# A macaron transformer kernel: constants loaded under an attention, a norm carried through the second quantised FFN, maxima of the second unit ahead, and the last full unit as two of 256 queries

## The edit

Four things change. The late constants, now without the experts' table but with the output weights of the first attention, are loaded in the first attention after the rows of its unit 2, and its output projection waits for them. The table is loaded by itself at the start of the second quantised FFN and split into bf16 parts by GpSimd there; the stage `LoadLate` is gone. The second quantised FFN also computes the moments and the norm that the next stage needs, as the first one did before. In every attention the first 14 maxima of unit 1 run between those of unit 0 and the first tick, four of them ahead of the "rows" step of unit 0. In the full attentions the last unit becomes two units of 256 queries, whose ticks are an exponential of two pairs of heads by 256 queries each, four score products and four value products.

```diff
 EARLY = dict(ident=P, flip=P, mask_q=P, mask_k=P, qk=P, ov=P, w0T=P, b0=P, vrT=P, cT=P, gate1=E,
-             wqkv2=3 * P, bqkv2=3 * P, wo2=P, bo2=P, cos2=NT * 32, sin2=NT * 32, iota=E,
+             wqkv2=3 * P, bqkv2=3 * P, cos2=NT * 32, sin2=NT * 32, iota=E,
              ka=KD, kab=KD, kc=NK)
-LATE = dict(wqkv3=3 * P, bqkv3=3 * P, wo3=P, bo3=P, cos3=NT * 32, sin3=NT * 32,
+LATE = dict(wo2=P, bo2=P, wqkv3=3 * P, bqkv3=3 * P, wo3=P, bo3=P, cos3=NT * 32, sin3=NT * 32,
             mqkv=3 * P, mout=P, mgate=P, mgateb=P, mscale=P, n1g=P, n1b=P, n2g=P, n2b=P,
-            moeg=E, moeb=E, table=3 * H1 + P + 1)
+            moeg=E, moeb=E)
...
@@ -1237,8 +1237,9 @@
 
 
 class QuantisedFFN(Stage):
-    def __init__(self, chip, before, carry=False):
+    def __init__(self, chip, before, carry=False, table=None):
         super().__init__(chip, before)
+        self.table = table
         sig = chip.sig
         self.wi, at = chip.take(0, 3 * H2)
         wf, at = chip.take(at, 3 * H2)
@@ -1257,11 +1258,18 @@
                              lambda k: wf[:, H2 + k * P:H2 + (k + 1) * P], H2 // P, HT, si)
         self.down = sig.claim("quantised_down", NC)
         self.added = sig.claim("quantised_added", NC)
-        self.ends = [self.added[-1], self.down[-1], self.hidden.acted[-1]]
+        self.ends = [self.added[-1], self.down[-1], self.hidden.acted[-1]] + ([table.part[-1]] if table else [])
 
     def sync(self, e):
         self.fence(e)
         e.dma_start(self.wi.bitcast(I32), self.c.d["wq"]).then_inc(self.loaded.sem, 16)
+        if self.table:
+            self.table.load(e)
+
+    def gpsimd(self, e):
+        if self.table:
+            self.fence(e)
+            self.table.gpsimd(e)
...
+    LEAD, EARLY, AHEAD = 9, 4, 14
 
     def __init__(self, causal):
         self.causal = causal
-        self.units = [(g, NC - 1 - k if g % 2 else k) for g in range(NG) for k in range(NC)]
+        self.units = [(g, NC - 1 - k if g % 2 else k, 0, TPC) for g in range(NG) for k in range(NC)]
+        if not causal:
+            g, k, _, _ = self.units.pop()
+            self.units += [(g, k, 0, TPC // 2), (g, k, TPC // 2, TPC)]
         self.steps, self.slots, self.tiles, self.exps = [], 0, 0, 0
         self.later = []
-        self.exp_of, self.tile_off, self.turned = [], [], []
-        self.rows_slot, self.out_slot, self.last_max, self.last_tile = {}, {}, {}, {}
+        self.exp_of, self.tile_off, self.turned, self.value_of = [], [], [], []
+        self.n_values = 0
+        self.rows_slot, self.out_slot, self.last_max, self.last_value = {}, {}, {}, {}
         self.lay_out()
 
     def slot(self):
@@ -1705,9 +1718,9 @@
         return self.slots - 1
 
     def maxima(self, u):
-        g, k = self.units[u]
+        g, k, qa, qb = self.units[u]
         chunks = range(k + 1 if self.causal else NC)
-        steps = [(u, pp, qt, kc, par) for pp in range(2) for qt in range(TPC) for kc in chunks for par in (1, 0)]
+        steps = [(u, pp, qt, kc, par) for pp in range(2) for qt in range(qa, qb) for kc in chunks for par in (1, 0)]
         if u == 0:
             steps.sort(key=lambda step: step[3])
...
+    def halved(self, u):
+        return self.units[u][3] - self.units[u][2] < TPC
+
+    def ticks(self, u):
+        return self.keys(self.units[u][1]) * (1 if self.halved(u) else 2)
...
     def values(self, u, j, first, last, half):
+        halved = self.halved(u)
+        if halved and not half:
+            return
         self.steps.append(("values", u, j, first, last, half))
+        if half:
+            self.value_of += [self.n_values] * (2 if halved else 4)
+            self.n_values += 1
         if last and half:
-            self.last_tile[u] = first + 3
+            self.last_value[u] = self.n_values - 1
             self.steps.append(("empty", u))
             self.later.append([4, ("out", u)])
...
         for step in self.maxima(0):
             self.run(step)
+        starts = [0]
+        for u in range(len(units)):
+            starts.append(starts[-1] + self.ticks(u))
+        pending, reached, total, clock = self.maxima(1), 1, 0, 0
+        queued = [(starts[1] - self.LEAD, len(pending))]
+        for n in range(min(self.AHEAD, len(pending) - 1)):
+            if n == self.EARLY:
+                self.tick(True)
+            self.run(pending.pop(0))
+            total += 1
         self.tick(True)
-        starts = [0]
-        for _, k in units:
-            starts.append(starts[-1] + 2 * self.keys(k))
-        pending, reached, queued, total, clock = [], 0, [], 0, 0
         waiting = []
-        for u, (g, k) in enumerate(units):
+        for u, (g, k, qa, qb) in enumerate(units):
             n_keys = self.keys(k)
             for j in range(n_keys):
                 first = self.tiles
-                for pp in range(2):
+                for pp in range(2)[self.halved(u):]:
                     while reached < min(u + 2, len(units) - 1):
                         reached += 1
                         pending += self.maxima(reached)
@@ -1781,8 +1812,9 @@
                     for _ in range(n - n // 2):
                         self.run(pending.pop(0))
                     self.tick()
-                    if waiting:
-                        self.values(*waiting[0], pp)
+                    for half in range(2) if self.halved(u) else (pp,):
+                        if waiting:
+                            self.values(*waiting[0], half)
...
+                if u == 2 and self.late:
+                    e.dma_start(c.early[:, 0:LATE_N], c.d["late"]).then_inc(self.late.sem, 16)
...
+                if j == 0 and (pp == 0 or plan.halved(u)):
                     e.wait_ge(*self.m_in[u % 2][u + 1 - (u % 2)])
                 if t > 3:
                     e.wait_ge(*self.exped[plan.exp_of[t - 4]])
-                for par in range(2):
+                for part in range(2) if plan.halved(u) else ():
+                    for par in range(2):
+                        ins = e.matmul(c.bank((t + par) % 4)[:, part * CH // 2:(part + 1) * CH // 2],
+                                       KT[half(par), j // TPC, 2 * g + part, j % TPC * P:(j % TPC + 1) * P],
+                                       QR[half(par), q, 2 * g + part, qa * P:qb * P], start=True, stop=True)
+                for par in () if plan.halved(u) else range(2):
                     ins = e.matmul(c.bank((t + par) % 4)[:, off:CH], KT[half(par), j // TPC, 2 * g + pp, j % TPC * P:(j % TPC + 1) * P],
                                    QR[half(par), q, 2 * g + pp, off:CH], start=True, stop=not diag)
...
-                e.wait_ge(*self.exped[plan.exp_of[first + 3]])
-                if j == 0 and part == 0:
+                e.wait_ge(*self.exped[plan.exp_of[first + (1 if plan.halved(u) else 3)]])
+                if j == 0 and (part == 0 or plan.halved(u)):
                     e.wait_ge(*(self.copied[u - 1] if u else self.zeroed[0]))
-                for hh in range(GH if a < b else 0):
+                for hh in range(GH if plan.halved(u) else 0):
+                    rhs = self.PB[:, (first + hh % 2) % self.PBS, hh // 2 * CH // 2:(hh // 2 + 1) * CH // 2]
+                    ins = e.matmul(c.bank(4)[32 * hh:32 * hh + VW, qa * P:qb * P], c.VA[:, j, GH * g + hh, :], rhs,
+                                   start=j == 0, stop=last, tile_position=(0, 32 * hh), skip_group_check=True)
...
+                e.activation(c.EV[:, u % 2, qa * P:qb * P], c.bank(4)[:, qa * P:qb * P], ACT.Copy).then_inc(self.copied.sem, 1)
...
-class LoadLate(Stage):
-
-
-    def __init__(self, chip, before):
-        super().__init__(chip, before)
-        self.late_in = chip.sig.dma("late_in")
-        self.cleared = chip.sig.claim("table_cleared", 1)
-        self.part = chip.sig.claim("table_part", 4)
-        self.ends = [self.part[-1]]
-
-    def sync(self, e):
-        c = self.c
-        self.fence(e)
-        e.dma_start(c.early[:, 0:LATE_N], c.d["late"]).then_inc(self.late_in.sem, 16)
+class Table:
+
+
+    def __init__(self, chip):
+        self.c = chip
+        n = 3 * H1 + P + 1
+        self.whole, self.rest = (chip.arena[:, at:at + n] for at in (8192, 10240))
+        self.loaded = chip.sig.dma("table_in")
+        self.part = chip.sig.claim("table_part", 6)
+
+    def load(self, e):
+        e.dma_start(self.whole[0:96, :], self.c.d["table"]).then_inc(self.loaded.sem, 16)
 
     def gpsimd(self, e):
-        self.fence(e)
-        e.memset(self.c.tableb[:, :], 0.0).then_inc(self.cleared.sem, 1)
-
-    def vector(self, e):
-        c = self.c
-        table, parts, rest = c.lp("table", E), c.tableb, c.arena[0:E, 0:3 * H1 + P + 1]
-        self.fence(e)
-        e.wait_ge(*self.late_in[0])
-        e.wait_ge(*self.cleared[0])
-        e.tensor_copy(parts[0:E, :], table).then_inc(self.part.sem, 1)
-        e.wait_ge(*self.part[0])
-        e.tensor_tensor(rest, table, parts[0:E, :], ALU.subtract).then_inc(self.part.sem, 1)
-        e.wait_ge(*self.part[1])
```

(112 more changed lines are left out.)

## The program it belongs to

```python
x = x + 0.5 * L2_ffn(layernorm(x))     # quantised FFN: int32 weights / 127, 128 -> 384 -> 128, silu(gate) * up
x = x + L2_attn(layernorm(x))          # 16 heads of 8 channels, rotary, full softmax over 2048 keys
x = x + 0.5 * L2_ffn(layernorm(x))
x = x + 0.5 * L3_ffn(layernorm(x))     # 16 heads, full softmax, scores times 2*sigmoid(z); gate; then 8 experts
x = x + L3_attn(layernorm(x))          # 16 heads, rotary, causal
x = x + 0.5 * L3_ffn(layernorm(x))     # again 16 heads, full, and experts

scores = einsum('bhqd,bhkd->bhqk', q, k) / sqrt(8)
ctx    = einsum('bhqk,bhkd->bhqd', softmax(scores), v)
```

## Baseline

| | before |
|---|---|
| median of 3 runs | 3977.75 us (3977.45 to 3983.65) |
| profiled execution | 3981.41 us, span 3979.6 us |
| TensorE matmul busy | 3539.2 us (89%) |
| VectorE busy | 3017.5 us (76%) |
| ScalarE busy | 2283.5 us (57%) |
| GpSimd busy | 145.5 us (4%) |
| VectorE reductions of maxima (L2004), 3456 | 2099.6 us, 679 ns each; idle before them 103.9 us |
| exponentials (L1963), 1856 | 1851.0 us, 1002 ns each; idle before them 489.1 us |
| granted TensorE clock, mean | 0.922 |
| chain of waits, by engine | PE 46%, DVE 44%, ACT 4%, DMA 2% |
| load of the late constants | 2184.5 KB, 9.3 us to landing |

### One profiled run, no edit

One profiled execution on the slowest core, in us unless ns is written; L12 is line 12 of the kernel. 1 busy time (PEld: TensorE's weight loads), 2 busy tenths in 40 slices (PEclk: granted clock), 3 DMA queues, 4 the chain that ended last, 5 costly groups with the idle time before them and its releaser, 6 DMA issues.

```text
span 3979.6 us, 72173 instructions
## 1 busy us (share of the span) xinstructions
PE 3539.2 (89%) x29276; PEld 1451.9 (36%) x29276; DVE 3017.5 (76%) x6604; ACT 2283.5 (57%) x2646; POOL 145.5 (4%) x397
## 2 busy tenths in 40 slices
PE   5889889879999996799999988499997899999886
PEld 3756756612222224122222254222224222222362
DVE  5255535689999954799999656697874999999547
ACT  2222232238888882388888822158575488888721
POOL 0000000110000000100000000200001000000000
PEclk8889889869999998699999989689898799999988
DMA  0010520130000001300000000400002100000000
GB/s 29 2 51 1 113 47 1 28 96 2 2 2 2 2 2 50 96 2 2 2 2 2 2 22 1 117 2 3 2 2 77 42 2 2 2 2 2 23 1 11
DMA packets 32732, 84.57 MB, mean 21 GB/s; under 512 B 10096, under 2 KB 25232, under 8 KB 26000
## 3 DMA queue, kind: packets, MB, share of 16 engines
q1 hardware_dynamic: 32256, 78.17, 7.3%
q10 hardware_dynamic: 144, 1.79, 0.1%
HBM read 65.24 MB, written 14.70 MB: 20 GB/s over the span
## 4 chain that ended last, share of the span: by engine, by line
PE 46%; DVE 44%; ACT 4%; issue 2%; DMA 2%; SPq 1%; POOL 1%; ACTq 0%; DVEq 0%; POOLq 0%
DVE pm L2004 37%; PE ps L1939 10%; PE ps L1906 6%; PE ps L1924 4%; PE ps L964 3%; PE ps L967 3%; PE ps L2228 3%; PE ps L1043 3%; PE ps L2204 3%; ACT arena L1963 2%; SPq L1352 1%; PE ps L1227 1%; PE ps L763 1%; DVE XN L298 1%; PE ps L1593 1%
## 5 line engine op out<-in xcount | busy, mean ns | idle before, releaser
L2004 DVE TENSOR_REDUCE pm<-ps 128x1 f32<-128x512 f32 x3456 | 2099.6, 679 | 103.9 <-PE ps L1906 99.2
L1963 ACT ACTIVATE arena<-ps 128x1024 f32<-128x1024 f32 (+3 forms) x1856 | 1851.0, 1002 | 489.1 <-PE ps L1924 342.8
L1906 PE MATMUL ps<-arena 64*128 64x512 bf16 (+2 forms) x3712 | 1296.2, 399 | 63.4 <-DMA arena<-parts_dram 39.5
L1939 PE MATMUL ps<-arena,VA 128*16 128x256 f32 (+1 forms) x14592 | 1142.0, 385 | 44.1 <-ACT EV L1983 25.5
L1924 PE MATMUL ps<-arena 64*128 64x512 bf16 (+1 forms) x3712 | 1054.8, 380 | 27.4 <-DMA arena<-m_dram 26.0
L1906 PEld LDWEIGHTS ps<-arena 64*128 64x128 bf16 x3712 | 331.0, 93 | 1132.3 <-DVE pm L2004 890.8
L1939 PEld LDWEIGHTS ps<-arena,VA 128*16 128x16 f32 x14592 | 240.7, 94 | 533.4 <-ACT arena L1963 422.6
L1924 PEld LDWEIGHTS ps<-arena 64*128 64x128 bf16 x3712 | 196.2, 94 | 125.1 <-issue 83.9
L983 ACT ACTIVATE EV<-ps 128x512 f32<-128x512 f32 x128 | 76.3, 598 | 203.5 <-PE ps L964 203.5
L995 DVE TENSOR_TENSOR arena<-EV,ps 128x512 f32<-128x512 f32 x128 | 87.8, 686 | 125.5 <-PE ps L967 120.9
L964 PE MATMUL ps<-XNT,arena 128*128 128x512 f32 x304 | 161.5, 614 | 2.3 <-DVE arena L1271 1.5
(11 more groups left out here) (269 smaller groups left out, 2663.6 us busy)
## 6 DMA issues: line engine op xcount, KB each, us to landing
arena<-parts_dram SPq DMA_DIRECT2D x192, 128.0 KB, 2.9
parts_dram<-parts SPq DMA_DIRECT2D x32, 384.0 KB, 3.0
arena<-k_dram SPq DMA_DIRECT2D x20, 528.0 KB, 11.1
arena<-in_pad SPq DMA_DIRECT2D x16, 512.0 KB, 7.8
parts<-k_dram SPq DMA_DIRECT2D x8, 528.0 KB, 6.3
arena<-in_w SPq DMA_DIRECT2D x4, 1024.0 KB, 5.9
early<-in_late SPq DMA_DIRECT2D x1, 2184.5 KB, 9.3
VA<-k_dram SPq DMA_DIRECT2D x4, 528.0 KB, 7.1
```

Source lines behind the costliest of these rows:

```text
L1906: ins = e.matmul(bank[:, 0:w], QR[half(par), q, 2 * g + pp, qt * P:(qt + 1) * P], KT[half(par), kc, 2 * g + pp, 0:w], start=True, stop=True)
L1939: ins = e.matmul(c.bank(4)[32 * hh:32 * hh + VW, a:b], c.VA[:, j, GH * g + hh, :], self.PB[:, (first + hh) % self.PBS, a:b], start=j == 0 ...
L1963: e.activation(self.PB[:, s:s + 2, offs[0]:CH], c.bank(t % 4, 2).rearrange("p (a t) -> p a t", a=2)[:, :, offs[0]:CH], ACT.Exp, scale=self ...
L2004: e.tensor_reduce(top, bank, AX, ALU.max).then_inc(self.emptied_v.sem, 1)
```

## A guess before measuring

VectorE's maxima were taken to bound the full attentions' middles, and ScalarE's exponentials the ticks after the last maximum. Gains of 17 + 24 + 7 + 0 = 48 us led from 3977.75 to about 3930 us, range 3914 to 3945 us.

## Timing with the edit

New time over old: 0.9909, so faster.

The changed kernel takes 3943.54 us (median of 4 runs, 3943.37 to 3945.05), against 3979.38 us for the kernel before in the same comparison: a ratio of 0.9909 (95% interval 0.9893 to 0.9924), 35.8 us less. The forecast was 3930 us, 48 us less. The traces differ by 38.0 us (3979.6 to 3941.6), and the table puts them side by side, each stretch from one landmark to the next.

A forecast was written before the change was run, and what follows sets the result against it.

The forecast's parts named there:

- Full attentions: At each full attention's start, fourteen maxima of the second unit fill VectorE's wait: 8 us, three times, 24 us.
- The split last unit: At the full attentions' ends, 32 maxima moved out of 16 ticks can win 3 us, taken back elsewhere: counted zero.
- The gap behind the FFN: Between the second quantised FFN and the next projection, moving load, table and norm takes off 17 of 19.4 us.
- The causal attention: At its start, 14 of 32 maxima holding back the second exponential go ahead, bringing about 7 us.
- The rival to slower: At attention ends, half units bind TensorE, lower its clock; early maxima delay first scores: about 3990 us, chance 0.01.

## Review

### Why the prediction was right in direction and 12 us too large

**The main cause.** The kernel fell from 3979.38 to 3943.54 us because 14 maxima of the second unit now run while the first unit's maxima travel to the query rows, and because the late constants no longer load between the FFN and the projections. With the maxima ahead taken away alone, the kernel took 3973.15 us, and its three full attentions 683.1 to 683.8 us in place of 675.7 to 675.9: 22.7 us, where the traces of the kernel before and the changed one differ by 38.0 us. The causal attention took 4.95 us more without them. The load, the table and the norm behind the FFN gave 16.5 us (57.65 to 41.19). At the head of that FFN 6.3 us were given back. The changed time lies 1.5 us inside the forecast range of 3914 to 3945 us, and some luck is in that: 2.0 us of the fall lie in the launch before the first attention, where nothing shows that the change won them.

**Full attentions: forecast 24 us, measured 22.7.** The step was 14 maxima, at 0.607 us of VectorE's time each, 8.5 us in all, moved out of its busy middle into its pause, less half a microsecond of delay. It held, with 7.4 to 7.9 us each. The delay was larger: the first exponential of the first attention comes 8.71 us after the join of the maxima in place of 7.43 (856.57 - 847.86 against 857.24 - 849.81), 1.3 us more. TensorE, granted 0.50 of its full clock there, works through the products of the early maxima first, eight of them (4.79 us) just before the first score product.

**The split last unit: forecast zero, measured 1.1 us in three attentions.** The forecast read that a tick of two maxima (1.21 us) costs little more than one of none, so that filling 16 empty ticks of each last unit wins little. That was right and decisive: ticks without maxima are not idle time, ScalarE fills them at 1.03 us. With the last unit whole again the attentions took 676.1 to 676.4 us, against 675.7 to 675.9. What the forecast had not seen is that a tick with one maximum is TensorE's, at about 1.09 us (28.61 of 28.90 us busy), between the 1.21 us of two and the 1.03 us of none. Nor had it that the turn behind the first attention takes 1.2 us more with the split, as the next paragraph says, which gives the 1.1 us back.

**The gap behind the FFN: forecast 17 us, 16.5 us there, but 6.3 us given back at the head of the same FFN.** The stretch itself fell as reckoned; load and table gave 13.4 us. The carried norm gave 3.05 us: with the norm alone put back behind the FFN, the stretch took 44.24 us in place of 41.19. The norm was worth under half of the 6.9 us that it takes there (1555.49 to 1562.41), since the last chunk's scaling and the small reduction stay in front of the first product. The step that failed is that the table's six operations on GpSimd were put down as free because GpSimd was idle. They run from 1500.55 to 1508.38 us, when VectorE scales the input norm of the FFN, on the path: four scalings took 4.79 us and four more 2.31 us in place of 1.11. With the six operations held until that norm was done, the stretch fell by 4.4 us, from 35.01 to 30.65 us; the kernel's time fell by 1.9 us, which its spread hides. The Trainium skill, in "SBUF — State Buffer", section "SBUF: two separate sides", calls the pair of SBUF ports that GpSimd and VectorE share an exclusive lock that the first taker keeps for a whole instruction; of VectorE's operations it names those in a two-port mode or with two inputs in SBUF. For these scalings the trace agrees: each transpose that waited for a scaling started about 0.14 us after a GpSimd operation ended. A further 1.2 us of the 6.3 us lie between the output turn behind the attention and the FFN's first moments (10.21 us in place of 8.99), where the granted clock in the window from 1484 to 1488 us was 0.71, against 1.00 in the same place before. The split last unit brings this: with that unit whole again the way took 9.06 us at a granted clock of 1.00, while in all four kernels that have the split the granted clock was 0.81 to 0.84 over the 4 us around the start of the turn. The last 0.7 us stay open.

**The causal attention: forecast 7 us, measured 3.9 at its front and 2.9 in all.** The step that failed took 14 of the 32 maxima of unit 1 off the way to the second exponential, and with them 7 us. But the old order already ran 16 of the 32 before the first scores, inside the pause; 16 stood behind them. Now 23 come before and 9 behind, so 7 fewer, at about 0.55 us each. With the early maxima taken away the front was longer by those 3.9 us, and the whole causal attention by 4.95. From the first scores to the join of unit 1's maxima it is 2559.46 - 2553.12 = 6.34 us against 10.18 us. The error was to count what moved and not what was still behind the scores. From the join of unit 1's maxima to the output turn the attention became 1.0 us longer (434.44 to 435.47 us), with the granted clock at its lower level for 59.5 us in place of 55.4.

**The sum.** Forecast 24 + 17 + 7 + 0 = 48 us. Measured in the traces: 22.6 in the full attentions, 16.5 less 6.3 around the FFN, 2.9 in the causal attention, and 2.3 elsewhere, 38.0 us; 2.0 of that in the launch up to the first attention. That part is not shown to be the change's: it wanders between the kernels, as told below. The medians show 35.8 us. So of the 12 us that are missing, 6.3 lie at the head of the FFN, 4.1 in the causal attention, 1.9 in the full attentions and the gap together and 2.2 between traces and medians, less the 2.3 won elsewhere.

**The rival to slower.** It had the half units bind TensorE and lower its clock at the ends of the attentions, at a price above what the gap gives. Part of it came: TensorE sets the pace of the ticks with one maximum, and the clock fell right behind the first attention, for 1.2 us. The price did not: up to 1485 us the granted clock stayed at 1.00, and each attention was shorter by 0.2 to 0.5 us with the split than without. The early maxima delayed the first exponential by 1.3 us and still brought 7.4 to 7.9 us an attention.

### What to carry to other kernels

Count for each moved operation what lies behind the point that waits, in the old order and the new: operations that already ran in the pause can't be gained again. Ticks at the end of a pipeline that look empty of one engine's work are worth only the difference between their pace and that of a full tick. And work put on an idle GpSimd isn't free while VectorE does SBUF-to-SBUF scaling on the path: a wait that places it a few microseconds later, where VectorE waits for products, took 4.4 us off the stretch, though the total showed only 1.9 of them.

### What the runs showed of the hardware

In the changed kernel a GpSimd cast of 32x897 took 0.93 us, as long as one of 96x897; both tensor operations took 1.88 us, on 96 partitions or 32. With the table's operations held until the norm was done, the first cast (96x897) began while VectorE was in an SBUF-to-SBUF operation (1508.62 to 1509.38 us) and took 1.22 us. The moments were not held up as the scalings were: four (L287) beside a GpSimd operation took 0.86 us at 1505.42 us, as long as four in the kernel before at 1509.13 us with GpSimd idle.

The first 225 us of the launch, up to the first turn of line L646, hold no code that the changed kernel and its four variants differ in; against the kernel before, only the initial load of constants is smaller than before the change. Yet they took 222.80 us in the changed kernel, 222.91, 224.48, 226.32 and 227.15 us in its four variants (no maxima ahead, last unit whole, table after the norm, norm not carried), and 224.91 us before. VectorE's busy time in this part agrees between the fastest and the slowest (95.51 us in both); TensorE's doesn't (166.06 and 170.21 us), and its granted clock was at the lower of its two levels, half of full speed, for 58.0 us in the changed kernel and 64.8 us in the two slowest. It was 58.0 us too in those that took 222.91, 224.48 and 224.91 us, so 2 us of the spread come without it. So part of a few microseconds between two kernels is the place at which the granted clock falls, and an effect of 1 to 5 us is better read from its own stretch than from the total. Why the low stretches fall where they do stays open.

The load of the late constants, 1864.0 KB, took 7.6 us to land under the first attention and cost it nothing that shows: 675.72 us with the load, 675.88 and 675.84 us in the two full attentions without.
